# Early expert loads in a twelve-layer kernel, and three kinds of engine loops written out

### What is the reference?

```python
x = x + _L0_attn_ref(_layernorm(x, axis=-1), ...)    # layer 1: 16 heads of 16, softmax
x = x + _L0_ffn_ref(_layernorm(x, axis=-1), ...)     # layer 2: switch heads, 5 experts
x = x + _L1_attn_ref(_layernorm(x, axis=-1), ...)    # layer 4: 16 heads of 16, softmax
x = x + _L2_attn_ref(_layernorm(x, axis=-1), ...)    # layer 7: linear attention, causal
x = x + _L2_ffn_ref(_layernorm(x, axis=-1), ...)     # layer 8: 16 dense experts and a shared one
x = x + _L3_attn_ref(_layernorm(x, axis=-1), ...)    # layer 10: s4d kernel, causal convolution
x = x + _L3_ffn_ref(_layernorm(x, axis=-1), ...)     # layer 11: two groups of 32 sparse experts

# layer 2, the two mixes around its attention
v = jnp.einsum('bthe,btek->bhtk', wv, xv)
out = jnp.einsum('bthe,bthk,ekd->btd', mask_o, attn, Wo)

# layer 11, for each of two groups (32 experts, top 2)
xs = x2[tok]
gate = lax.ragged_dot(xs, wg, group_sizes)
up = lax.ragged_dot(xs, wu, group_sizes)
ys = lax.ragged_dot(jax.nn.silu(gate) * up, wd, group_sizes)
return jnp.zeros_like(x2).at[tok].add(ys * flat_w[order][:, None])
```

### What does the change do?

The first 36 experts are loaded into a tensor that lives from before the convolution, and the loads are issued by SyncE in the convolution's block, which waits for them before it ends; the sparse layer takes that tensor, so its first group has no wait for weights. The s4d kernel's buffer is kept to the end as well. The self attentions (layers 1, 2, 4, 7), both switch mixes and the dense experts lose their engine loops: every turn is written out, with constants in place of registers.

```diff
--- before.py
+++ after.py
@@ -1440,12 +1440,7 @@
         def turns(eng, body):
 
 
-            for t in (0, 1):
-                body(t, t)
-            with eng.Fori(1, TT // 2 - 1) as i:
-                for u in range(2):
-                    body(i * 2 + u, u)
-            for t in (TT - 2, TT - 1):
+            for t in range(TT):
                 body(t, t % 2)
 
         def there(t, ahead):
@@ -1842,34 +1837,32 @@
             @block.gpsimd
             def _(pool):
                 pool.sem_inc(summed, 2)
-                with pool.Fori(0, TT // 2) as i:
-                    for u in range(2):
-                        n = i * 2 + u
-                        pool.wait_ge(summed, n + 1)
-                        hold_waits(pool, m)
-                        for e in range(POOLS):
-                            last = nc.gpsimd.tensor_tensor(prod[:, u, e, :, :], left(n)[:, e], right(n)[:, e], ALU.mult)
-                        last.then_inc(multiplied, 1)
+                for n in range(TT):
+                    u = n % 2
+                    pool.wait_ge(summed, n + 1)
+                    hold_waits(pool, m)
+                    for e in range(POOLS):
+                        last = nc.gpsimd.tensor_tensor(prod[:, u, e, :, :], left(n)[:, e], right(n)[:, e], ALU.mult)
+                    last.then_inc(multiplied, 1)
 
             @block.vector
             def _(dve):
-                with dve.Fori(0, TT // 2) as i:
-                    for u in range(2):
-                        n = i * 2 + u
-                        dve.wait_ge(summed, n + 1)
-                        hold_waits(dve, m)
-                        for e in range(POOLS, E):
-                            last = nc.vector.tensor_tensor(prod[:, u, e, :, :], left(n)[:, e], right(n)[:, e], ALU.mult)
-                        last.then_inc(by_dve, 1)
-                        dve.wait_ge(by_dve, n + 1)
-                        dve.wait_ge(multiplied, n + 1)
-                        src = prod[:, u, :, :, :].rearrange(order)
-                        out = dst[:, bass.ds(n, 1), :]
-                        if len(src.shape) == 4:
-                            out = out.rearrange("p o (e d) -> p (o e) d", e=E)
-                        else:
-                            out = out.rearrange("p o n -> p (o n)")
-                        nc.vector.tensor_reduce(out, src, AX.X, ALU.add).then_inc(summed, 1)
+                for n in range(TT):
+                    u = n % 2
+                    dve.wait_ge(summed, n + 1)
+                    hold_waits(dve, m)
+                    for e in range(POOLS, E):
+                        last = nc.vector.tensor_tensor(prod[:, u, e, :, :], left(n)[:, e], right(n)[:, e], ALU.mult)
+                    last.then_inc(by_dve, 1)
+                    dve.wait_ge(by_dve, n + 1)
+                    dve.wait_ge(multiplied, n + 1)
+                    src = prod[:, u, :, :, :].rearrange(order)
+                    out = dst[:, bass.ds(n, 1), :]
+                    if len(src.shape) == 4:
+                        out = out.rearrange("p o (e d) -> p (o e) d", e=E)
+                    else:
+                        out = out.rearrange("p o n -> p (o n)")
+                    nc.vector.tensor_reduce(out, src, AX.X, ALU.add).then_inc(summed, 1)
 
 
 def to_features_block(nc, m, a, cols):
@@ -2152,12 +2145,8 @@
 
         def turns(eng, body, **ends):
 
-            left = (n_experts - 1) % 2 or 2
             body(eng, 0, 0, **{k: v for k, v in ends.items() if k == "first"})
-            with eng.Fori(0, (n_experts - 1 - left) // 2) as i:
-                for v in (1, 2):
-                    body(eng, i * 2 + v, v % 2)
-            for e in range(n_experts - left, n_experts):
+            for e in range(1, n_experts):
                 body(eng, e, e % 2, **({"last": True} if "last" in ends and e == n_experts - 1 else {}))
 
         with engines_block(nc, m) as block:
@@ -2335,7 +2324,7 @@
 TAPS = 8
 
 
-def causal_convolution_block(nc, m, t, kern):
+def causal_convolution_block(nc, m, t, kern, kept):
 
     ctx, sb, ps, sem = scope(nc, m)
     DIAGS = 4
@@ -2353,7 +2342,9 @@
             def _(sp):
                 sp.dma_start(m.wo[:, 0:KD, :], t["k_w"]).then_inc(loaded, 16)
                 sp.dma_start(m.bo[0:1, :], t["k_b"]).then_inc(loaded, 16)
-                sp.wait_ge(loaded, 32)
+                for e in range(32 + SPARE_EXPERTS):
+                    sp.dma_start(kept[:, e, :], t["l_experts"][e]).then_inc(loaded, 16)
+                sp.wait_ge(loaded, 16 * (2 + 32 + SPARE_EXPERTS))
 
             @block.gpsimd
             def _(pool):
@@ -3057,7 +3048,10 @@
 GROUP_TILES = 2 * TOK // P + 31
 
 
-def sparse_experts_block(nc, m, t, zeroed, slots_x, slots_y):
+SPARE_EXPERTS = 4
+
+
+def sparse_experts_block(nc, m, t, zeroed, slots_x, slots_y, w):
 
 
 
@@ -3066,12 +3060,11 @@
     N, NE = 64, 32
     G = 2 * TT
     W = 6 * P
-    X, Y, R, SPARE = 8, 6, 8, 4
+    X, Y, R, SPARE = 8, 6, 8, SPARE_EXPERTS
     ctx, sb, ps, sem = scope(nc, m)
     with ctx:
         w_gate, rev = sb("gate", [P, KD, N]), sb("rev", [P, NE])
         tri, count = sb("tri", [P, P]), sb("count", [P, 1])
-        w = sb("w", [P, NE + SPARE, W])
         mx, sums = sb("mx", [P, G]), sb("sums", [P, G])
         total = sb("total", [P, N])
         n_tiles = sb("n_tiles", [P, 2, NE])
@@ -3096,7 +3089,7 @@
         logits_ps, before_ps, total_ps, turn_ps = gu_ps[0], gu_ps[1], y_ps[0], y_ps[1]
 
         loaded = sem("loaded")
-        w_in = [sem(f"w_in{g}") for g in range(2)]
+        w_in = sem("w_in")
         logits_full, logits_ready, shifted, valued = (
             sem(x) for x in ("logits_full", "logits_ready", "shifted", "valued"))
         chosen, counted, mapped, turned, map_ready = (
@@ -3133,10 +3126,6 @@
             def _(sp):
                 for buf, name in loads:
                     sp.dma_start(buf, t[name]).then_inc(loaded, 16)
-                for e in range(NE):
-                    sp.dma_start(w[:, e, :], t["l_experts"][e]).then_inc(w_in[0], 16)
-                for e in range(SPARE):
-                    sp.dma_start(w[:, NE + e, :], t["l_experts"][NE + e]).then_inc(w_in[1], 16)
 
                 def load_x(g, j):
                     n = tile(g, j)
@@ -3160,7 +3149,7 @@
                         store_y(*divmod(n - 3, GROUP_TILES))
                         e = n - 3 - 15 + SPARE
                         if SPARE <= e < NE:
-                            sp.dma_start(w[:, e - SPARE, :], t["l_experts"][NE + e]).then_inc(w_in[1], 16)
+                            sp.dma_start(w[:, e - SPARE, :], t["l_experts"][NE + e]).then_inc(w_in, 16)
                 for k in range(Y):
                     sp.wait_ge(y_stored[k], 16 * len(range(k, 2 * GROUP_TILES, Y)))
 
@@ -3221,8 +3210,8 @@
 
                 def up(g, j):
                     n = tile(g, j)
-                    if j == 0:
-                        pe.wait_ge(w_in[g], NE * 16)
+                    if g == 1 and j == 0:
+                        pe.wait_ge(w_in, (NE - SPARE) * 16)
                     pe.wait_ge(xT_ready, n + 1)
                     if n >= 2:
                         pe.wait_ge(h_ready, n - 1)
@@ -3421,7 +3410,7 @@
                     mixture_of_depths_layer(nc, m, t, factor)
                     project_and_norm_block(nc, m, 8, bias=True, gated=factor, norm=not last)
             elif layer == 11:
-                sparse_experts_block(nc, m, t, zeroed, slots_x, slots_y)
+                sparse_experts_block(nc, m, t, zeroed, slots_x, slots_y, kept)
             elif layer == 8:
                 groups, n, k = 1, 16, "i"
                 N = groups * n
@@ -3436,9 +3425,10 @@
                 if not last:
                     project_and_norm_block(nc, m, 0)
             elif layer == 10:
-                with nc.sbuf_tensor("s4d_kernel", [P, KD, SEQ], F32) as kern:
-                    state_space_kernel_block(nc, m, t, kern, zero_rows, slots_x, zeroed)
-                    causal_convolution_block(nc, m, t, kern)
+                kern = ctx.enter_context(nc.sbuf_tensor("s4d_kernel", [P, KD, SEQ], F32))
+                state_space_kernel_block(nc, m, t, kern, zero_rows, slots_x, zeroed)
+                kept = ctx.enter_context(nc.sbuf_tensor("expert_weights", [P, 32 + SPARE_EXPERTS, 6 * P], F32))
+                causal_convolution_block(nc, m, t, kern, kept)
                 project_and_norm_block(nc, m, 2, bias=True, norm=not last)
         store_x_block(nc, m, out)
```

### What did one profiled run look like?

How to read it: one execution, slowest core, us unless ns; L and a number is a source line. 1 busy time by engine, 2 the same in 40 slices (tenths; PEclk the granted TensorE clock), 3 DMA queues, 4 the chain that set the end, 5 groups by cost and what they waited for, 6 DMA issues and landing times. The chain is left out here.

```text
span 5165.7 us, 105091 instructions
## 1 busy us (share of the span) xinstructions
PE 4392.9 (85%) x41868; PEld 3382.8 (65%) x41868; DVE 3138.3 (61%) x5295; ACT 2327.1 (45%) x4138; POOL 1068.7 (21%) x811
## 2 busy tenths in 40 slices
PE   6999999999986347999977799999687899998667
PEld 4676767676764134888854688787476787876355
DVE  4777777777745574444342577776455677776733
ACT  2454545454533121444431466666233566664233
POOL 1344343443324230000030000000321000000022
PEclk9999999999998676999988799999888899999778
DMA  2111111111100002333200111110011111110285
GB/s 64 39 44 39 44 39 45 39 46 38 46 27 5 15 13 76 109 113 111 68 12 30 39 41 40 38 40 25 11 37 39 40 39 40 40 40 26 87 289 172
DMA packets 223149, 276.89 MB, mean 54 GB/s; under 512 B 34148, under 2 KB 192619, under 8 KB 221804
## 3 DMA queue, kind: packets, MB, share of 16 engines
q1 hardware_dynamic: 215820, 251.65, 16.2%
q0 software_dynamic: 6880, 18.85, 1.7%
HBM read 250.86 MB, written 29.88 MB: 54 GB/s over the span
## 5 line engine op out<-in xcount | busy, mean ns | idle before, releaser
L1250 DVE TENSOR_REDUCE b_max_parts<-b_maxima 128x4 f32<-128x1024 f32 (+1 forms) x448 | 497.9, 1111 | 260.4 <-PE b_maxima L1090 251.6
L534 POOL TENSOR_TENSOR b_e_sum<-b_e_sum,b_e 128x1024 f32<-128x1024 f32 (+1 forms) x176 | 422.8, 2402 | 741.3 <-ACT b_e L740 741.3
L839 DVE TENSOR_TENSOR b_eL<-b_e,b_eH 128x1024 fp32r<-128x1024 f32 (+1 forms) x208 | 444.6, 2137 | 120.8 <-ACT b_eH L743 119.3
L1220 ACT ACTIVATE b_e<-b_scores 128x1024 f32<-128x1024 f32 (+1 forms) x416 | 405.3, 1022 | 168.8 <-PE b_scores L1111 168.7
L740 ACT ACTIVATE b_e<-b_pair 128x1024 f32<-128x1024 f32 (+1 forms) x208 | 213.1, 1025 | 436.5 <-PE b_pair L603 436.5
L792 DVE TENSOR_REDUCE b_max_parts<-b_pair 128x1 f32<-128x1024 f32 (+1 forms) x256 | 252.2, 988 | 210.4 <-PE b_pair L577 210.3
L603 PE MATMUL b_pair<-b_qH,b_kHX 128*128 128x512 f32 (+1 forms) x832 | 346.4, 416 | 5.5 <-DVE b_qS L807 2.6
L1107 PE MATMUL b_scores<-b_q_of_pair,b_keys 32*128 32x128 f32 x6656 | 313.3, 300 | 9.6 <-ACT b_e L1220 8.1
L1107 PEld LDWEIGHTS b_scores<-b_q_of_pair,b_keys 32*128 32x128 f32 x6656 | 257.5, 182 | 53.3 <-issue 39.5
L1062 PE MATMUL b_kv<-b_cX,b_w_hi 128*128 128x256 f32 (+1 forms) x896 | 272.2, 314 | 21.1 <-DVE b_cX L1243 19.6
L1262 DVE TENSOR_TENSOR b_e_of_both<-b_e 128x1024 f32<-128x1024 f32 x192 | 235.3, 1225 | 86.1 <-ACT b_e L1220 78.4
(11 more groups left out here) (550 smaller groups left out, 11693.6 us busy)
## 6 DMA issues: line engine op xcount, KB each, us to landing
b_raw<-in_ctx_tiles_dram SPq DMA_DIRECT2D x192, 256.0 KB, 2.7
b_raw<-in_ctx_tiles_dram SPq DMA_DIRECT2D x208, 224.0 KB, 2.5
b_w<-in_l_experts_dram SPq DMA_DIRECT2D x64, 384.0 KB, 6.3
b_ctx_for_stats<-in_ctok_dram SPq DMA_DIRECT2D x96, 193.0 KB, 2.5
b_ctx_tok<-in_ctok_dram SPq DMA_DIRECT2D x96, 192.0 KB, 2.7
b_xT<-in_ctxT_dram SPq DMA_DIRECT2D x48, 256.0 KB
slots_x<-zero_rows SPq DMA_DIRECT2D x94, 128.0 KB, 1.8
b_x_in<-slots_x SPq DMA_DIRECT2D x94, 128.0 KB, 2.9
```

The costliest lines, as they stand in the source:

```text
L534: nc.gpsimd.tensor_tensor(es[0:KT[n], u, :], es[0:KT[n], u, :], e[0:KT[n], s, :], ALU.add).then_inc(es_added, 1)
L839: nc.vector.tensor_tensor(eL[r, s, :], e[r, s, :], eH[r, s, :].bitcast(F32), ALU.subtract).then_inc(eL_ready, 1)
L1220: nc.scalar.activation(e[0:n, s, o, :].rearrange("p (c r n) -> p r c n", c=KD, r=PAIRS), Q[0:n, :, o, :, :], ACT.Exp).then_inc(exp_done, 1)
L1250: nc.vector.tensor_reduce(mx[:, half * 4:half * 4 + 4, (v + ahead) % VISITS], M[:, :, :].rearrange("p x (y n) -> p (x y) n", y=2)[:, :, 0: ...
```

### How long did it take before?

| | |
|---|---|
| median of 3 runs | 5164.43 us |
| lowest, highest | 5154.88, 5165.85 us |
| profiled execution | 5167.57 us |
| its span from first to last instruction | 5165.7 us |
| busy: PE, PEld, DVE, ACT, POOL | 85%, 65%, 61%, 45%, 21% |
| mean granted TensorE clock | 0.914 |
| DMA moved | 276.89 MB, mean 54 GB/s |

### What happened to the run time?

The kernel needs nearly the same time, 0.36% less.

The changed kernel took 5141.84 us (median of 6 runs, 5133.22 to 5149.74) against 5163.97 us of the kernel before (6 runs, 5154.88 to 5165.85): ratio 0.9964, 95% interval 0.9948 to 0.9981.

What follows compares the result with a forecast made beforehand. No single bound was named; the expert loads were held not to be what the sparse layer waits for. Early load 1, dense loops 0.7 and attention loops 3.2 made about 5 us off 5164: 5159 us, range 5148 to 5167.

Steps and rivals of the forecast that it cites:

- The early load is free, and worth at most 1 us: Convolution and sparse layer: loads land before the convolution ends, its wait costs nothing; first scatters and routing gain at most 1 us.
- Fourteen dense turns at 0.05 us: Dense experts: a looped turn takes 8.41 us, one written out 8.36 us; fourteen of them give 0.7 us.
- Twelve gaps of 0.27 us in the attentions, 3.2 us: Self attentions: the loop's turn back costs 0.27 us on DVE; four attentions with three iterations each give 3.2 us.
- Nothing in the switch mixes, as DVE and POOL take turns: Switch mixing: no gain added for writing out the loops, since DVE and POOL take turns there anyway.
- Layers without an edit keep their time: Unedited layers: not stated in the prediction; its sum of about 5 us has no term for them.
- the sum of 5 us: Whole kernel: gains of about 1 + 0.7 + 3.2 = 5 us of 5164.
- The rival, that loads filling the DMA engines starve PE's instruction fetch in the convolution, 5177 us: Convolution: early loads delay PE's and ACT's instruction fetching, longer program fetches more; 10 to 15 us, 5177 us; slower 0.08.

### Why was the prediction wrong?

**The main cause.** The change made the kernel 22 us faster by the medians of six executions each (15 to 17 us against later series of 20 and 26 executions of the kernel before), and in the traces it lies where the change does nothing: PE was granted its full clock for more of the time there. The resampler of layer 3, whose source is untouched and whose instructions are the same in number, took 681.6 and 681.4 us in two executions before and 663.1 and 661.1 us in two after, at a mean granted TensorE clock of 0.92 and 0.95. Before, PE fell back from 2.4 to 1.2 GHz some 106 us into that layer, while it was busy in every stretch of 5 us, and stayed there for 34 us; after, it stayed for 3 us in one execution and did not fall in the other. The same two matmuls took 2.06 us at the low clock and 1.10 us at the full one. The cross attention of layer 6 gave another 4 us (818.9 and 818.4 against 814.7 and 814.9 us) at a mean clock of 0.95 and 0.96. Over the whole kernel PE's busy time fell by 21 us in the first pair of traces and 11.5 us in the second, with not one matmul less. How much of it holds for every execution is better told by all eleven traces: with looped attentions layer 3 took 665.7 to 681.6 us and with written-out ones 660.9 to 663.1 us, 13 us less in the mean, and layer 6 4 us less. The Trainium skill, in "TensorE: Matmul & The Clock Gate", section "HAM oscillation — how this bites in real kernels", counts the loss as the time at the low clock times one half. By that rule and the two mean clocks of layer 3 the difference is an estimated 681.6 x 0.08 less 663.1 x 0.05, some 21 us. The trace, with 18.5 us, roughly agrees.

**Which part of the change leads there.** All loops written out, without the early load, gave 0.9964 of the time before (0.9950 to 0.9978), all of the gain. The self attentions alone written out gave 0.9982 (0.9968 to 0.9995), between half and three quarters of it (11 of 15 us by the medians), with layers 3 and 6 as short as in the changed kernel and no gain in the attention layers themselves. The switch mixes alone and the dense experts alone gave 0.9995 and 0.9998, and both intervals hold 1. The middles of these two add up to 0.0007 of the 0.0018 that are missing; whether they act only together with the attentions stays open, since the intervals overlap and no run tried the pairs. Nor did a run tell which of the four attentions counts.

**How, as far as it goes.** Why the clock is granted sooner is not shown. A mere pause of about 2 us ahead of layer 3, a block with one DVE memset of 0.91 us, changed nothing (1.0005, 0.9990 to 1.0020); no other shift was tried. Written-out code moves the places at which PE's next 16 KB of instructions is fetched. In the looped kernels one such packet, of 0.95 to 1.45 us, falls among the first context loads of layer 3; moving it away with 116 empty instructions, all loops kept, brought PE's wait for its first rows from 6.90 to 7.56 us down to 6.41 us, but layer 3 came only to 671.4 us and the total to 0.9994 (0.9982 to 1.0006). So the fetch is one part of what sets the start of PE's work on the context, and not by itself the cause. In eleven executions layer 3 is mostly shorter where that work starts sooner, but not in every one: one with looped attentions started 85.0 us into the layer and then had 14 us at half clock, and two with written-out attentions started at 85.4 and 85.5 us and had none. That the start decides the clock is therefore not shown. What shortens layer 6 stays open.

Point by point:

- *The early load is free, and worth at most 1 us.* Right within what shows: alone it gave 0.9995 (0.9983 to 1.0007), and the sparse layer took 256.6 to 257.1 us in three traces with it and 257.1 to 259.8 us in eight without. The convolution's layer kept its length (136.9 and 137.2 us) with the loads beside it at 220 GB/s, and the way from the sparse layer's small loads to its first rows went from 56.5 to 56.4 us. The load had never been what that layer waited for; the stall that is really there, on the last of the other 28 experts, the change leaves (6.47 us before, 6.59 us after).
- *Fourteen dense turns at 0.05 us.* Right by the turn, which went from 8.41 to 8.36 us. The layer as a whole took 0.9 and 1.2 us less in the two traces after, but with all loops written out and no early load it took 189.3 us against 188.4, so the 0.7 us forecast is below the scatter of one trace.
- *Twelve gaps of 0.27 us in the attentions, 3.2 us.* Wrong as a term, twice. The count was too high: of the eight tiles two are written out at either end, so the loop has two iterations an attention and not three, and the trace of before shows the gap once in layer 1 (0.27 us). And the gap did go, but DVE waits for PE ahead of the last tile (2.81 us, with the attentions alone written out as before), so what it saved bought nothing. Layers 1, 4 and 7 took 376.5 us together with the attentions alone written out, 376.5 and 374.6 us in the two traces of the kernel before. A gap on a nearly full engine was taken for time without looking at who waits last.
- *Nothing in the switch mixes, as DVE and POOL take turns.* Wrong, by 1 to 3 us: layer 2 went from 249.4 and 249.8 us to 247.5 and 246.5 us, and to 248.6 us with the mixes alone written out. The two engines do not take turns there. DVE's instructions follow each other without a wait, and POOL, a turn ahead, waits 3.01 us a turn for DVE. So DVE alone sets the pace, and each step of its loop is time. Before, its reductions start 6.71 us apart, with 0.16 us between the end of the products and the reduction; after, they are 6.60 us apart, with 0.04 us. The sixteen turns of the two mixes at 0.11 us make 1.8 us:

```profile
1760.33 4.50 DVE L1872 TENSOR_REDUCE c_v<-b_prod 128x2560 f32 x1
1764.73 2.15 DVE L1862 TENSOR_TENSOR b_prod<-c_xvg,c_wv 128x512 f32 x2
1765.12 3.70 POOL L1851 TENSOR_TENSOR b_prod<-c_xvg,c_wv 128x512 f32 x3 [3.01 <-DVE c_v L1872]
1767.04 4.50 DVE L1872 TENSOR_REDUCE c_v<-b_prod 128x2560 f32 x1
```

```profile
1761.20 4.50 DVE L1865 TENSOR_REDUCE c_v<-b_prod 128x512 f32<-128x2560 f32 x1
1765.62 2.14 DVE L1855 TENSOR_TENSOR b_prod<-c_xvg,c_wv 128x512 f32<-128x512 f32 x2
1765.88 3.81 POOL L1845 TENSOR_TENSOR b_prod<-c_xvg,c_wv 128x512 f32<-128x512 f32 x3 [2.78 <-DVE c_v L1865]
1767.80 4.50 DVE L1865 TENSOR_REDUCE c_v<-b_prod 128x512 f32<-128x2560 f32 x1
```

- *Layers without an edit keep their time.* This was never written down, only assumed in the sum of 5 us, which puts them at nothing without a reason, and it is the step that failed: the clock granted in untouched layers changed, and the assumption hid 18.5 us of layer 3 and 4 us of layer 6. The numbers before held a warning. The clock row of the page before has a 6 at slice 16, the first part of layer 3, and the three times before spread over 11 us with identical code. The range of 5148 to 5167 us was too narrow below. That the written-out code would move the clock at all could not be read from those rows.
- *The rival, that loads filling the DMA engines starve PE's instruction fetch in the convolution, 5177 us.* It did not happen: PE was busy for 60.36 us in that stretch, against 60.41. A fetch among loads did go with a longer wait elsewhere, in layer 3, and there it was in the kernels with looped attentions (6.90 to 7.56 us of wait, against 6.41 with the fetch moved away).

### What carries over to other kernels?

When a kernel runs for milliseconds at a clock that rises and falls, split the two traces by layer before any theory: here the seven edited layers together gained nothing (2.0 and 3.9 us more), and two untouched ones gave 23 and 24 us in two pairs of traces. Take a second pair, too: a third untouched layer, with 5.1 us in the first pair, lost 1.5 us in the second. Test an edit's worth on the times of many executions, since one trace of the kernel before showed 681 us in layer 3 and one with the same loops 671. A loop's own cost counts on the engine that runs without a wait and that the others wait for, as DVE in the mixes (0.11 us a turn), and not on one that waits for another at the end of the stage, as DVE in the attentions.

### What did the runs show of the hardware?

- In layer 3 the granted clock fell from 2.4 to 1.2 GHz while PE was busy in every 5 us stretch, and the time until 2.4 GHz was granted again differed between executions of the same layer: 34, 31, 17, 14, 3 us or no fall at all. The layer took 681.6 us with 34 us at the low clock and 660.9 us with none.
- One 16 KB packet of PE's instructions among other loads took 0.95 to 1.45 us; with it PE waited 6.90 to 7.56 us for its rows (six executions), without it 6.41 or 6.42 us (five).
- 36 loads of 384 KB went beside the convolution at a mean of 220 GB/s without changing PE's or DVE's time there (60.36 and 43.22 us busy, before 60.41 and 43.22).
- The kernel before, on one chip and in one sitting, ran between 5138.15 and 5172.68 us (26 runs), which is 34.5 us and more than the whole gain.
